# Row numbers beyond the table for trailing padding, and gathers with a bound, in a graph layer with a mixture of experts

**Profiler page.** How to read it: one execution, slowest core, us unless ns; L and a number is a source line. 1 busy time by engine, 2 the same in 40 slices (tenths; PEclk the granted TensorE clock), 3 DMA queues, 4 the chain that set the end, 5 groups by cost and what they waited for, 6 DMA issues and landing times.

```text
span 3465.3 us, 33934 instructions
## 1 busy us (share of the span) xinstructions
PE 2354.6 (68%) x8572; PEld 1358.5 (39%) x8572; DVE 1998.6 (58%) x5223; ACT 904.1 (26%) x2525; POOL 2155.4 (62%) x2211
## 2 busy tenths in 40 slices
PE   6563555566555655658677777777777778788994
PEld 3452333333333433335222223222222223587884
DVE  8997444444444444446565566666666667666643
ACT  4695000000000000003222222222222233455442
POOL 4486666666666666667766666666666665224565
PEclk7555677776777778678898888988888888999997
DMA  0214333333333333332533333333333333334444
GB/s 26 76 5 105 91 93 94 91 94 91 94 91 91 94 91 95 89 95 74 163 92 93 92 93 92 93 90 91 94 91 93 91 94 114 104 122 123 133 136 125
DMA packets 172711, 329.21 MB, mean 95 GB/s; under 512 B 43611, under 2 KB 108833, under 8 KB 172519
## 3 DMA queue, kind: packets, MB, share of 16 engines
q0 software_dynamic: 103872, 259.13, 26.5%
q1 hardware_dynamic: 68647, 67.92, 6.1%
HBM read 284.40 MB, written 42.11 MB: 94 GB/s over the span
## 4 chain that ended last, share of the span: by engine, by line
PE 44%; DVE 17%; another core or an unknown queue 16%; issue 10%; DVEq 5%; POOL 3%; DMA 3%; ACT 1%; POOLq 0%; SPq 0%; ACTq 0%
PE ps L1077 32%; DVE big L1115 11%; PE ps L1929 5%; DVEq L1086 4%; PE ps L1903 3%; POOL edge_list L545 2%; DVE graph L1108 2%; DMA edge_list<-big 2%; PE ps L1205 1%; DVEq L1115 1%; PE ps L1881 1%; DVE node L789 1%; PE ps L1134 0%; PE ps L1952 0%
## 5 line engine op out<-in xcount | busy, mean ns | idle before, releaser
L1077 PE MATMUL ps<-arena,graph 128*128 128x258 f32 (+1 forms) x3512 | 1593.0, 600 | 853.2 <-DVE graph L1108 607.4
L1115 DVE TENSOR_TENSOR big<-ps,big 128x258 f32 (+1 forms) x1756 | 981.6, 559 | 867.0 <-remote 549.8
L1077 PEld LDWEIGHTS ps<-arena,graph 128*128 128x128 f32 x3512 | 740.0, 232 | 1702.2 <-DVE graph L1108 906.2
L1049 POOL DMA_INDIRECT arena<-xn_table,graph x878 | 831.4, 947 | 433.0 <-issue 200.6
L1049 POOL DMA_INDIRECT arena<-h_table,graph x878 | 840.0, 957 | 417.5 <-issue 211.6
L1108 DVE TENSOR_SCALAR graph<-iota,graph 128x128 f32<-128x128 f32 x1756 | 532.8, 303 | 323.7 <-issue 242.6
L1062 ACT ACTIVATE arena<-arena 128x256 f32<-128x256 f32 x878 | 364.0, 416 | 879.5 <-DMA arena<-h_table,graph 827.5
L1143 ACT ACTIVATE late<-ps 128x256 f32<-128x256 f32 x49 | 18.8, 383 | 1002.0 <-remote 861.8
L1501 POOL DMA_INDIRECT arena<-xn_table,node x118 | 122.1, 1035 | 221.2 <-PE ps L1881 155.3
L1929 PE MATMUL ps<-arena 128*128 128x128 f32 x944 | 130.0, 282 | 41.2 <-issue 27.7
L545 POOL DMA_INDIRECT edge_list<-big x64 | 115.0, 1797 | 66.6 <-issue 51.1
(11 more groups left out here) (290 smaller groups left out, 1807.5 us busy)
## 6 DMA issues: line engine op xcount, KB each, us to landing
y_table<-big SPq DMA_DIRECT2D x57, 256.0 KB
arena<-xn_table,graph POOLq DMA_INDIRECT x878
arena<-h_table,graph POOLq DMA_INDIRECT x878
xn_table<-node SPq DMA_DIRECT2D x7, 896.0 KB, 4.4
h_table<-node SPq DMA_DIRECT2D x7, 896.0 KB, 4.1
node<-in_x SPq DMA_DIRECT2D x1, 6144.0 KB
late<-h_table SPq DMA_DIRECT2D x12, 512.0 KB
xn_table<-big SPq DMA_DIRECT2D x12, 512.0 KB
```

What stands on the lines that cost most here:

```text
L1049: e.indirect_dma_start(out=row, out_offset=None, in_=table, in_offset=bass.IndirectOffsetOnAxis(ap=idx[:, k:k + 1], axis=0)).then_inc(s_ro ...
L1077: e.matmul(out_, hot[:, k % HOTS, :], moving, start=True, stop=True).then_inc(s_sum[i], 1)
L1115: e.tensor_tensor(block, ps[a % BANKS][:, 0:width], block, ALU.add).then_inc(s_add[i], 1)
```

**Starting point.**

| | us |
|---|---|
| median of 3 runs | 3456.92 (3453.61 to 3461.66) |
| profiled execution, its own time | 3467.03 |
| its span | 3465.3 |
| busy: PE / PEld / DVE / ACT / POOL | 2354.6 / 1358.5 / 1998.6 / 904.1 / 2155.4 |
| L1049, gathers from xn_table, 878 | 831.4 |
| L1049, gathers from h_table, 878 | 840.0 |
| queue of all indirect transfers (q0) | 26.5% of the span of 16 DMA engines |

**Task.**

```python
def _L0_gnn_ref(X, edge_index, W_root, W_neigh, b):
    n = X.shape[0]
    row, col = (edge_index[0], edge_index[1])
    ones = jnp.ones((row.shape[0],), dtype=X.dtype)
    deg = jax.ops.segment_sum(ones, row, num_segments=n)
    denom = jnp.maximum(deg, 1.0)[:, None]
    neigh_sum = jax.ops.segment_sum(X[col], row, num_segments=n)
    neigh_mean = neigh_sum / denom
    H = jax.nn.relu(X @ W_root + neigh_mean @ W_neigh + b)
    diffs = jnp.abs(H[row] - H[col]) ** 2.0
    gg = jax.ops.segment_sum(diffs, row, num_segments=n) / denom
    return jnp.tanh(gg)
...
edge_index = jnp.stack([src, dst])
x = x + _L0_gnn_ref(_layernorm(x, axis=-1), edge_index, L0_gnn_W_root, L0_gnn_W_neigh, L0_gnn_b)
x = x + _L0_ffn_ref(_layernorm(x, axis=-1)[None], ...)[0]
return x
```

**Modification.** The table `far` held, for each place of the tiles 831 to 877, a row number inside the table (times 256), which was added to the edge code where that code was 0. It now holds one number for all, 2 x 49 x 128 = 12,544 (times 256), beyond the 6272 rows of the table. The gathers of both passes get a bound of 6271: a place whose row number is greater is left out, and no error is raised for it. Padding in the tiles 0 to 830 still has the row number 0. The other gathers and scatters of the kernel have no bound, as before.

```diff
-            e.iota(far[:, :], [[CODE, NT - T]], base=0, channel_multiplier=CODE * ((N - NT + T) // P),
-                   **ALL_ONE).then_inc(s_const, 1)
+            e.memset(far[:, :], float(2 * NB * P * CODE)).then_inc(s_const, 1)
...
                 row = rows2[:, slot, :] if i else rows1[:, slot, 0:D]
                 e.indirect_dma_start(out=row, out_offset=None, in_=table,
-                                     in_offset=bass.IndirectOffsetOnAxis(ap=idx[:, k:k + 1], axis=0)
-                                     ).then_inc(s_row[slot], 16)
+                                     in_offset=bass.IndirectOffsetOnAxis(ap=idx[:, k:k + 1], axis=0),
+                                     bounds_check=NB * P - 1, oob_is_err=False).then_inc(s_row[slot], 16)
```

**Estimate beforehand.** The prediction took GpSimd's gathers to set the pace of both edge-tile passes. Between 6 us from a shorter drain and 23 us from quick emptied gathers it took about 8 us off, with no bound cost: 3449 us, range 3426 to 3525.

**Outcome.** Change in run time: +0.86%.

| | before | after |
|---|---|---|
| median of 10 runs each, us | 3459.27 (3451.47 to 3466.49) | 3486.86 (3482.18 to 3497.54) |
| ratio after / before, 95% interval | | 1.0086 [1.0071, 1.0101] |
| profiled execution, its own time / span, us | 3467.03 / 3465.3 | 3480.21 / 3478.5 |

The account below looks back on a forecast made before the run.

Parts of the forecast that it names:

- gain of 8 us from the emptied gathers: Both passes: gathers of tiles that are padding throughout move no rows; about 8 us taken, between 6 and 23 us.
- price of the bound: All 1756 gathers: no cost in the 8 us forecast; only the case for slower gave it 30 ns each, +42 us.
- GpSimd sets the pace: Two passes over 878 edge tiles: GpSimd needs about 1.26 us a tile; VectorE and TensorE need 0.63 and 0.89 us.
- The waits of 421 us: GpSimd's waits for ring slots in the two passes, taken as 246.5 and 174.6 us in all.
- reserve that gives back a fifth: GpSimd's present waits for ring slots would absorb a fifth of 30 ns added to each of 1756 gathers.
- The emptied gathers shorten the drain: End of each pass: if emptied gathers keep their GpSimd time, only the drain shortens, 3 us a pass, 6 us in all.
- quick on GpSimd: End of each pass: if emptied gathers are quick, GpSimd's pace falls to that of the other engines, saving 23 us.
- 23 emptied tiles a pass: End of each pass: about 23 tiles are padding throughout and move no rows, as 49 blocks leave half a tile each.
- gain of 3 us a pass: Drain from last gather to last addition, 11 to 12 us, of which perhaps 3 us a pass go.
- The other side: All 1756 gathers dearer by an instruction in the gap or longer GpSimd loop: +42 us, 3491 us; slower had chance 0.35.
- The chances: Whole kernel: faster by over 0.2% 0.45, within 0.2% 0.20, slower by over 0.2% 0.35.

**Why the prediction was wrong.**

The prediction was 3449 us, 8 us faster, with a range from 3426 to 3525 us; measured were 3486.86 us against 3459.27 us, a ratio of 1.0086 [1.0071, 1.0101]. The time is inside the range, but the sign is wrong. What failed is the sum behind the forecast: it had a gain of 8 us from the emptied gathers (those of tiles that are padding throughout), of which the runs show nothing, and it put the price of the bound at nothing, which the runs show to be 28 to 30 us.

**The rest.** With one MOVE a pass in place of 1756, the long gathers kept, the kernel took 3464.92 us, ratio 1.0011 [0.9997, 1.0025]. So the longer gathers cost 4 us by the ratio and 8 us by the medians, and perhaps nothing. The step from there to the kernel with the MOVEs ahead of the wait is 0.0020, 7 us (4.5 us by the medians), with intervals that overlap. It may be their code: the trace has 14 more packets of instructions, and a kernel with one small memset for each gather, with the same 14 packets more and gathers that start every 1.25 us as before, came out at 1.0019 [1.0008, 1.0029]. That the fetches are the reason was not shown.

Point by point:

1. *GpSimd sets the pace, 1.26 us a gather, 1100 of 1250 us in each pass.* The pace holds, but what was built on it does not. The remaining 150 us of each pass are waits on a full ring. (The waits of 421 us that the forecast set beside them, 246.5 and 174.6 us at 440 places, contain the usual gap of 0.30 us each; without it they are 289 us, some 145 us a pass.) I treated them as a reserve that gives back a fifth of any added GpSimd time. It gave back nearly all. With one MOVE a pass the bound makes each gather 52 ns longer, 1756 x 52 ns = 91 us in all, and the waits on a full ring, every excess counted, went from 288.6 to 204.3 us, 84 us less. The two passes grew by 5.3 us in the traces and the time by 4 to 8 us. GpSimd is the limit between TensorE's and VectorE's pauses (VectorE starts no addition for over 3 us, about every 15 to 17 tiles in the kernel before), and in a pause it runs up against the ring. A slower GpSimd comes to the full ring later and waits there for a shorter time: the places where it lost more than 0.5 us are 133 instead of 137, but the time lost is less.

2. *The emptied gathers shorten the drain, or are quick on GpSimd: 6 to 23 us, 8 us taken.* This step failed first. An emptied gather takes GpSimd the same 1.00 us, and its packets are all sent, 16 bytes long instead of 4096. The forecast of 23 emptied tiles a pass was close (25.6 by the packets). The drain, from the start of the last gather to the end of the last addition, went from 12.0 to 11.8 us in the first pass and from 13.4 to 9.0 us in the second; but in a second kernel whose instructions are those of the one before it was 11.4 and 10.2 us, so a single trace shows no gain of 3 us a pass. (The forecast took the drain as 11 to 12 us; from start to start its rows give 11.5 and 12.7.) With the bound on the last 47 gathers of each pass alone the ratio was 1.0001 [0.9988, 1.0015]: what is gained beyond the price of the 94 bounds is 4 us at most.

3. *The other side: the bound makes every gather dearer, 30 ns each, a fifth absorbed, 3491 us.* The outcome lies 4 us from this, and both things that it named are there: longer work of GpSimd on each gather (56 ns, not 30) and one more instruction. But the sum that gave 3491 us was right by chance. The longer work was absorbed but for 4 to 8 us, and the instruction does not lengthen the gap, which stays 0.30 us where gathers follow each other. Its cost came where the sum had no term: at some 125 restarts (gathers that had to wait for their slot), 0.50 us each. That is 62 us of later starts at most, and 15 to 19 us at the end. The rest must have been absorbed, most likely by shorter waits at the next full ring; this was not shown by itself.

4. *The chances.* I gave faster 0.45 and slower 0.35, for a gain on 46 gathers against a price on 1756. The forecast named that price and had no row for it, while the row for the gain was missing too. The count should have decided.

What stays open: whether restarts that are late by these 0.50 us cost as much when the gathers are short. The kernel meant for it, without bounds but with a register write ahead of each gather, had no MOVE in its trace and was equal to the one before. What makes TensorE and VectorE pause was not looked into. And TensorE's granted clock, as a mean over the execution, goes with the late restarts: it was 0.781 to 0.794 in all 16 executions of the two kernels that had them, and 0.797 to 0.813 in the seven with the MOVE ahead of the wait (before: 0.793 to 0.810). The kernel with the memsets, which has no late restarts, also went down to 0.784, at a ratio of 1.0019, so the clock alone does not make the cost; what part of the 15 to 19 us came by way of it was not separated.

**What to carry to other kernels.**

An option of an instruction that is read from a register can put a register write ahead of every use; if a wait stands ahead of both, the write takes the wait, and the real instruction is no longer ready at the engine when the wait ends. Look at the distance from release to start at restarts, not only at the gap in free running, and write the register once (ratio 1.0011 here) or ahead of the wait (1.0031), not behind it (1.0086). Where a ring lets a producer wait, add up those waits first: here they took up 84 of 91 us of longer gathers, and emptying 51 of 1756 gathers saved 6.7 MB without a gain in time that could be measured.

**What the hardware showed that was not expected.**

- A gather with a bound takes GpSimd 0.998 to 1.002 us (before: 0.946) in the first pass, whether it moves 128 rows or none, and for each four rows that are left out a packet of 16 bytes is still sent in place of one of 4096.
- From a MOVE of 29 ns that had to wait to the start of the gather behind it are 0.73 us, in 115 of 123 places; where gathers follow each other the MOVE does not lengthen the gap, which stays at 0.30 us.
- A memset of 0.12 us between two gathers fits into the gap of 0.30 us between them and does not delay the next.
